# Second pass of a gated attention layer: the turn of attn moved ahead of channel quarter 0, its lo part first in DVE's step, transfers for two tiles at a time

**Trace summary.** How to read it: one execution, slowest core, us unless ns; L and a number is a source line. 1 busy time by engine, 2 the same in 40 slices (tenths; PEclk the granted TensorE clock), 3 DMA queues, 4 the chain that set the end, 5 groups by cost and what they waited for, 6 DMA issues and landing times.

```text
span 1632.5 us, 27913 instructions
## 1 busy us (share of the span) xinstructions
PE 1578.8 (97%) x10008; PEld 1266.5 (78%) x10008; DVE 1227.3 (75%) x2321; ACT 943.6 (58%) x1580; POOL 902.9 (55%) x705
## 2 busy tenths in 40 slices
PE   6999999999999999999879999999999999999997
PEld 6677777777777777776558888888888888888886
DVE  6688888888888888886646767777777767776776
ACT  5666666666666666665425555555555555555554
POOL 0267777777777777778833344334433444344332
PEclk9999999999999999999859999999999999999999
DMA  9666666666666666665626999999999999999994
GB/s 349 209 211 218 225 209 211 226 212 217 216 220 209 216 224 214 212 221 200 231 84 212 390 388 389 391 390 389 394 391 391 396 388 389 399 385 391 392 393 204
DMA packets 94057, 473.42 MB, mean 290 GB/s; under 512 B 10321, under 2 KB 11361, under 8 KB 44769
## 3 DMA queue, kind: packets, MB, share of 16 engines
q1 hardware_dynamic: 93920, 471.65, 78.2%
HBM read 303.83 MB, written 167.77 MB: 289 GB/s over the span
## 4 chain that ended last, share of the span: by engine, by line
PE 93%; issue 2%; DVE 2%; POOL 1%; DMA 1%; ACT 1%; SPq 0%; POOLq 0%; DVEq 0%; ACTq 0%
PE ps L499 20%; PE ps L468 13%; PE ps L632 8%; PE ps L616 7%; PE ps L506 5%; PE ps L604 5%; PE ps L605 4%; PE ps L607 4%; PE ps L606 4%; PE ps L637 4%; PE ps L635 4%; PE ps L636 4%; PE ps L592 3%; PE ps L531 3%; PE ps L524 3%
## 5 line engine op out<-in xcount | busy, mean ns | idle before, releaser
L418 POOL TENSOR_TENSOR stage<-ring,r_bc 128x1024 f32<-128x1024 f32 x128 | 305.4, 2386 | 459.4 <-DVE ps L1035 453.6
L915 DVE BATCH_NORM_STATS2 bnst<-ring 128x6 f32<-128x512 f32 x512 | 316.0, 679 | 56.5 <-ACT ring L698 56.4
L499 PE MATMUL ps<-ring,ATs 128*128 128x512 f32 x768 | 354.0, 597 | 0.6 <-ACT soft L685 0.5
L1035 DVE TENSOR_TENSOR ps<-ps,stage 128x512 f32<-128x512 f32 x256 | 177.8, 695 | 224.3 <-PE ps L607 224.3
L774 ACT ACTIVATE ps<-ps 128x512 f32<-128x512 f32 x256 | 149.0, 582 | 315.6 <-DVE ps L1035 315.6
L1041 DVE TENSOR_TENSOR ring<-ps,ring 128x1024 f32<-128x1024 f32 x256 | 300.4, 1215 | 3.6 <-ACT ps L774 3.6
L698 ACT ACTIVATE ring<-ps 128x1024 f32<-128x1024 f32 x256 | 248.1, 1021 | 54.6 <-PE ps L468 54.2
L468 PE MATMUL ps<-ident,stage 128*128 128x128 f32 x2048 | 246.5, 274 | 10.8 <-DMA stage<-in_x_dram 9.5
L468 PEld LDWEIGHTS ps<-ident,stage 128*128 128x128 f32 x2048 | 228.3, 141 | 12.9 <-issue 5.7
L499 PEld LDWEIGHTS ps<-ring,ATs 128*128 128x128 f32 x768 | 136.0, 190 | 124.0 <-issue 122.4
L768 ACT ACTIVATE stage<-ps,Tcol,rstd 128x512 f32<-128x512 f32 x256 | 199.6, 780 | 37.8 <-PE ps L637 23.2
(11 more groups left out here) (147 smaller groups left out, 2692.0 us busy)
## 6 DMA issues: line engine op xcount, KB each, us to landing
stage<-in_x_dram SPq DMA_DIRECT2D x128, 1024.0 KB, 5.1
ring<-in_x_dram SPq DMA_DIRECT2D x128, 1024.0 KB, 9.8
out_dram<-ring SPq DMA_DIRECT2D x128, 1024.0 KB, 7.4
attn_spill<-attn SPq DMA_DIRECT2D x128, 256.0 KB, 2.2
attn<-attn_spill SPq DMA_DIRECT2D x128, 256.0 KB, 9.9
ring<-in_L_conv_Wq_dram SPq DMA_DIRECT2D x1, 1024.0 KB, 8.4
ring<-in_L_conv_Mk_dram SPq DMA_DIRECT2D x1, 256.0 KB, 5.2
ring<-in_L_conv_Mv_dram SPq DMA_DIRECT2D x1, 256.0 KB, 4.3
```

The lines of the kernel that those rows point to most:

```text
L418: pool.tensor_tensor(xr[:, i % 2, :, :], xt, r_bc[:, b % 2, :].unsqueeze(1).to_broadcast([P, 4, CC]), ALU.mult).then_inc(xr_ready, 1)
L499: pe.matmul(bank, ATs[:, par, c, :], ring[:, n % X_SLOTS, c * ST:(c + 1) * ST], start=(c == 0), stop=False, skip_group_check=True)
L915: ins = dve.bn_stats(bnst[:, s // SB % 2, c, s % SB, :], ring[:, s % X_SLOTS, c * ST:(c + 1) * ST])
```

**Old kernel.**

| what | value |
|---|---|
| time, median of 3 | 1635.32 us (1631.23 to 1635.51) |
| the profiled execution's own time | 1634.49 us |
| its span | 1632.5 us |
| TensorE matmul busy | 97% |
| DVE, ScalarE, GpSimd busy | 75%, 58%, 55% |
| DMA in most of the second pass | some 390 GB/s, nine tenths busy |
| store of one tile, issue to landing (median) | 7.4 us |

**Reference program.**

```python
# x: (16, 64, 64, 512) f32;  C = 512, K = 128
def ref(x, Wq, bq, Mk, Mv, bv, gamma, beta):         # called with x = group_norm(x, 32 groups)
    q = einsum('bhwc,dc->bhwd', x, Wq) + bq
    attn = softmax(einsum('bnc,kc->bnk', q.reshape(b, h*w, c), Mk), axis=1)
    attn = attn / (1e-9 + attn.sum(axis=2, keepdims=True))
    out = einsum('bnk,ck->bnc', attn, Mv) + bv
    out = (out - mean(out)) * rsqrt(var(out) + 1e-5) * gamma + beta   # over all tokens of all images
    out = out.reshape(b, h, w, c) + x
    return where(out > 0, out, 0.2 * out)
# result: x_in + ref(group_norm(x_in), ...)
```

**Patch.** TensorE turns attn of tile i+2 before channel quarter 0 of tile i+1 and no longer between turn_back(i, 0) and channel quarter 1. ScalarE copies its hi part after the second leaky of the step before. DVE makes its lo part at the beginning of the step and no longer after finish(i, 0). The sync engine waits for two tiles, then issues their two stores, two loads of x and two of attn.

```diff
-GROUP = 1
+GROUP = 2
@@ sync
             for g in range(0, NS, GROUP):
 
+                for h in range(2):
+                    sp.wait_ge(y_ready[h], g + GROUP)
                 for i in range(g, g + GROUP):
                     q = i % X_SLOTS
-                    for h in range(2):
-                        sp.wait_ge(y_ready[h], i + 1)
                     sp.dma_start(y_st[i], ring[:, q, :]).then_inc(y_stored[q], 16)
@@ tensor
                     token_side(i - 1, 1)
                     turn_back(i - 1, 1)
+                if i + 2 < NS:
+                    turn_attn(i + 2)
                 if i + 1 < NS:
                     channel_side(i + 1, 0)
                 if i >= 1:
                     token_side(i, 0)
                 turn_back(i, 0)
-                if i + 2 < NS:
-                    turn_attn(i + 2)
                 if i + 1 < NS:
                     channel_side(i + 1, 1)
@@ scalar
             evict(0, 0)
             evict(0, 1)
+            copy_attnT(2)
             evict(1, 0)
             for i in range(NS):
                 b = i // SB
                 leaky(i, 0)
-                if i + 2 < NS:
-                    copy_attnT(i + 2)
                 if i + 1 < NS:
                     evict(i + 1, 1)
...
                 leaky(i, 1)
+                if i + 3 < NS:
+                    copy_attnT(i + 3)
                 if i + 2 < NS:
                     evict(i + 2, 0)
@@ vector
             for i in range(NS):
                 b = i // SB
+                if i + 2 < NS:
+                    split_attn(i + 2)
                 add_x(i, 0)
                 if i >= 1:
                     finish(i - 1, 1)
                 finish(i, 0)
-                if i + 2 < NS:
-                    split_attn(i + 2)
```

**Estimate beforehand.** The second pass was taken as bound by TensorE together with one exchange with DVE. Steps 9 to 13 us, late lo parts 1 to 2 us and last stores about 2.7 us more gave 1648 us, range 1641 to 1656.

**After the run.** The kernel now needs 1.0% more time.

The changed kernel takes 1651.01 us (median of 5, 1649.53 to 1652.0) against 1635.51 us before (median of 5); the ratio is 1.010, 95% interval 1.0086 to 1.0114. It is slower by 15.5 us. That lies within the stated range, 3 us above the 1648 us that were forecast.

The account below looks back on a forecast made before the run.

Parts of the forecast that it names:

- The transfers: Two-tile stores and loads: matter only at the end, where the last two stores leave together, about 2.7 us more.
- The stretch that lost work: TensorE from turn back 0 to the next token half 1: stays 2.24 us, idle time grows from 0.41 to about 0.85 us.
- The stretch that gained work: TensorE from token half 1 through token half 0: the 0.44 us turn of attn replaces a 0.34 us stop.
- 0.07 to 0.10 us a tile: Net growth per tile in the second pass, over some 126 tiles 9 to 13 us.
- late lo parts: DVE's lo part of attn may come late in steps that also split weights, 1 to 2 us in all.
- ready a tile early: DVE's lo part, in its new place, is ready this early, which ends the 0.34 us stop before channel quarter 0.
- whatever is put into it: TensorE's second stretch, from turn back 0 to the next token half 1, takes 2.24 us regardless of its work.

**Why the prediction was right.**

**The main cause, in numbers.** The kernel became slower because the turn of attn (four 128x128 transposes on TensorE, 0.44 us a tile) left a stretch whose length DVE sets and entered one whose length TensorE's own work sets, where it ended a stop of only 0.34 us. The step grew from 6.03 to 6.13 us. An image of eight tiles took 48.37 us before and 49.16 us after, 0.10 us a tile. The three changes of order without the two-tile transfers took 1647.7 us against 1635.3 us: 12.4 us, over some 126 tiles 0.10 us each. The transfers added about 2 us at the end.

**The stretch that lost work.** The forecast said that the stretch of TensorE between token half 0 and the next token half 1 is timed by DVE, and that taking the turn of attn (0.44 us) out of it saves nothing. This is right: the stretch took 2.24 us before and after, and the idle time at its end grew from 0.41 to 0.84 us. The reason was shown by changing DVE's order alone. With DVE's second finish of the tile before put ahead of add_x, and no work removed, the step fell from 6.13 to 5.69 us in five of an image's eight tiles and to 6.02 to 6.10 us in the three in which DVE also works on weights, and the kernel took 1610.5 us, against 1651.0 us for the changed kernel. The bank that token half 1 needs is freed by that finish, which otherwise stands behind an add_x that waits for token half 0.

**The stretch that gained work.** The forecast read a stop of 0.34 us ahead of channel quarter 0, which the profile puts down to issue, as the wait for the lo part (the remainder of the turned attn, which DVE computes), and said that the new order on DVE ends it. With TensorE's turn moved alone, and DVE's lo part left behind the finish, a stop of 0.39 us remained and the kernel took 1690.5 us, 55.3 us more than before. So the 0.44 us of the turn are paid in full in this stretch. With ScalarE's copy and DVE's lo part moved as well it took 1647.7 us, 42.9 us less, which is 0.34 us a tile: the stop.

**What was off in the sum.** The forecast had 0.07 to 0.10 us a tile, 9 to 13 us. The upper end was right. The forecast doesn't say where its lower end comes from; near it, 0.06 us, lies the difference in starts of weight loads from turn back 1 to channel quarter 0, 0.80 us before and 0.86 us after, but the loads of channel quarter 0 then take 0.44 us to the next start where they took 0.39 us behind the stop. The terms of the forecast add up to 12.7 to 17.7 us, and its 1648 us is the sum of the lowest ones. Measured were 12.6 us in the steps, nothing for late lo parts and 2.9 us in the tail, together 15.5 us. So the steps were taken 3.6 us too small and the late lo parts 1 us too large, which cancel in part; that much of the closeness is luck.

**The lo part and DVE's queue.** The forecast put the lo part about half a microsecond ahead of the next add_x; it was 0.42 to 0.47 us in plain steps. It also allowed 1 to 2 us for steps in which DVE splits weights. That term came to nothing: in such a step the lo part still ended 0.39 us before add_x, and 0.33 us before it in the step in which DVE scales them. The forecast called the lo part "ready a tile early". It is ready 3.66 us before the turn of attn that waits for it (1328.82 and 1332.48 us), little more than half a step, and that is enough.

**The transfers.** The forecast was 2.7 us, at the end only. With the two-tile transfers alone the kernel took 1637.5 us against 1635.3 us, 2.2 us more, and the time from the last finish to the end of the span was 7.5 us instead of 4.7 us. No step grew.

**A sentence that said too much.** The forecast said that the DVE-timed stretch takes 2.24 us "whatever is put into it". With four more transposes a step in it, 0.44 us, the steady step stayed as it was, but the kernel took 1660.4 us, 9.4 us more than the changed kernel. In three of an image's eight steps TensorE prepares the next image there, and two of these grew, by 0.17 and 0.43 us. Room in a stretch ends where its idle time ends, and it must be read in the fullest step, not in the steady one.

**The rule of the busiest engine.** TensorE's matmuls are busy for 97% of the span before and 95% after. The Trainium skill, Perfetto Trace Analysis, Identifying the Most-Contended Engine, warns that the matmul busy share is no good measure of how close TensorE is to its roofline. This case agrees: at 95% an exchange of two instructions in DVE's order still took 40.5 us off the kernel's time. The same page, Optimization Strategy, has one look for gaps between slices and for the semaphore that ends them; here the gaps of the weight loads, 0.34 and 0.41 us, carried the sum for the step.

**What to carry to other kernels.**

Cut the step of the busiest engine at its stops, and ask for each piece who sets its length. Work moved from a piece that another engine times into one that the engine's own work times costs its full length, here 0.44 us a tile, less only the stop that it fills or that goes with it, here 0.34 us. A move in the other direction is free up to the idle time of that piece in its fullest step: 0.44 us put into 0.84 us of idle time cost nothing here, and up to 0.43 us where other work had used it up. A wait at the end of such a piece was cured here in the other engine's order: the operation that frees the buffer went ahead of the one that waits for new data, and the kernel took 1610.5 instead of 1651.0 us.

**What the runs showed that was not expected.**

The matmuls' busy time fell from 1578.8 to 1566.9 us, with the same 10008 matmuls, a granted clock of 1.00 in the second pass of both, and a span that is 15.5 us longer. Records of matmuls overlap in the trace: those of one token half start 0.12 us apart and last 0.28 us, so short stops vanish in them. The waits of L604, the first operation of a token half, were 2.0 us before and 37.9 us after on the matmul row; on the weight load row they were 35.6 and 86.3 us. The Trainium skill, Perfetto Trace Analysis, Per-engine timelines, says that the end of a TensorE record is estimated from the instruction's size and the SBUF delay and not observed; that the records of a token half last 0.28 us each while they start 0.12 us apart fits this. In this kernel the short stops are read from the weight loads.

A wait for DVE can stand as "issue" in the profile. The stop before channel quarter 0 did, 110 times and 34.4 us in all, and each time the loads went on 0.07 to 0.08 us after the end of the lo part. With the turn alone moved, 124 stops of the weight loads before it stood as "issue", 46.0 us, while the matmul row named DVE's lo part for 109 waits at the same place. Where one row has no releaser, the other may have it.
